# Attention block and binary convolution: sign words kept on chip, planes formed in both halves, inverse-transform sums by VectorE in 16-bit integers

**Profiler page.** The page is one execution under the profiler, slowest core; times in us unless marked ns, Lnnn a source line. Parts: engine busy times, 40 slices in busy tenths (PEclk is TensorE's granted clock), DMA queues, the critical chain, the costliest instruction groups (busy, mean ns, idle before and its releaser), DMA issues.

```text
span 1555.0 us, 31057 instructions
## 1 busy us (share of the span) xinstructions
PE 1393.4 (90%) x9100; PEld 819.2 (53%) x9100; DVE 1353.8 (87%) x2100; ACT 1107.5 (71%) x1628; POOL 808.0 (52%) x584
## 2 busy tenths in 40 slices
PE   6999999999999999999999998688888888999930
PEld 3666666666666666666666665433333333444410
DVE  5888999898899899989989998698889898778877
ACT  5888888888888888888888777345555655444437
POOL 4443454454345345444434442168988888666620
PEclk9999999999999999999999999889999999999975
DMA  6988988888888888898888999679988997899989
GB/s 200 186 204 209 220 206 209 213 203 212 215 211 207 206 220 208 208 215 199 213 215 210 223 219 223 162 247 311 300 307 302 317 302 258 275 306 315 312 303 368
DMA packets 660741, 374.74 MB, mean 241 GB/s; under 512 B 606304, under 2 KB 607200, under 8 KB 660448
## 3 DMA queue, kind: packets, MB, share of 16 engines
q1 hardware_dynamic: 660704, 374.28, 87.7%
HBM read 131.01 MB, written 92.21 MB: 144 GB/s over the span
## 4 chain that ended last, share of the span: by engine, by line
PE 56%; DVE 14%; DMA 10%; issue 8%; POOL 7%; ACT 3%; SPq 1%; DVEq 1%; POOLq 0%; ACTq 0%
PE psum L986 19%; PE psum L912 12%; PE psum L914 11%; PE psum L913 11%; DMA v_scratch<-v 7%; POOL mm L497 5%; DVE v L294 3%; DVE zb L843 3%; POOL mm L496 2%; PE psum L958 2%; DVE s_all L815 1%; DVE p L716 1%; DMA pT<-p 1%; DVE p L712 1%; DMA out<-zb 1%
## 5 line engine op out<-in xcount | busy, mean ns | idle before, releaser
L712 DVE TENSOR_SCALAR_CACHE_REDUCE p<-psum 128x1024 f32<-128x1024 f32 x256 | 312.4, 1220 | 78.5 <-PE psum L986 78.3
L986 PE MATMUL psum<-tp 128*128 128x512 f16 x1536 | 373.8, 379 | 4.3 <-POOL tp L466 4.1
L716 DVE SCALAR_TENSOR_TENSOR p<-p,rden 128x1024 bf16<-128x1024 f32 x256 | 362.4, 1416 | 4.3 <-ACT p L547 3.8
L571 ACT ACTIVATE p<-psum,shift 128x1024 f32<-128x1024 f32 x256 | 284.7, 1112 | 88.7 <-DVE p L712 88.0
L547 ACT ACTIVATE p<-p,rden 128x1024 f16<-128x1024 f32 x256 | 293.9, 1148 | 72.1 <-DVE rden L695 70.9
L480 POOL TENSOR_TENSOR y<-y 128x256 f16<-128x256 f32 x128 | 97.3, 760 | 450.1 <-DVE y L726 450.1
L912 PE MATMUL psum<-pT,g 128*128 128x256 f16 x1024 | 279.0, 272 | 22.0 <-issue 19.9
L914 PE MATMUL psum<-pT,g 128*128 128x256 f16 x1024 | 279.1, 273 | 0.0
L913 PE MATMUL psum<-pT,g 128*128 128x256 bf16 x1024 | 279.0, 273 | 0.0
L1055 PE MATMUL psum<-v,wu 128*128 128x512 fp8e4 x1152 | 257.0, 381 | 4.6 <-DVE s_all L811 4.3
L986 PEld LDWEIGHTS psum<-tp 128*128 128x128 f16 x1536 | 147.6, 98 | 163.4 <-POOL tp L466 4.6
(11 more groups left out here) (126 smaller groups left out, 2385.4 us busy)
## 6 DMA issues: line engine op xcount, KB each, us to landing
xb<-x SPq DMA_DIRECT2D x32, 1024.0 KB, 7.1
out<-zb SPq DMA_DIRECT2D x64, 512.0 KB, 4.9
x<-x SPq DMA_DIRECT2D x31, 1024.0 KB, 5.9
xb<-z_scratch SPq DMA_DIRECT2D x43, 512.0 KB, 6.5
y_scratch<-y SPq DMA_DIRECT2D x32, 512.0 KB, 2.9
yb<-y_scratch SPq DMA_DIRECT2D x32, 512.0 KB, 9.1
z_scratch<-zb SPq DMA_DIRECT2D x16, 1024.0 KB, 9.7
v_scratch<-v SPq DMA_DIRECT2D x30, 544.0 KB, 9.7
```

The source lines that it names most:

```text
L571: eng.activation(p32[:, t % 2], S[t % 2].rearrange("p a n -> p (a n)"), ACT.Exp, bias=shift[:, t % 2:t % 2 + 1], scale=SCORE_F, accum_out= ...
L712: eng.tensor_scalar(p32[:, t % 2], S[t % 2].rearrange("p a n -> p (a n)"), -SCORE_F, None, ALU.mult, ALU.min, accum_out=shift[:, t % 2:t % ...
L716: eng.scalar_tensor_tensor(p16_lo[:, nt % RING], p32[:, nt % 2], rden[:, nt % 2:nt % 2 + 1], p16[:, nt % RING, 0], op0=ALU.mult, op1=ALU.s ...
L986: last = eng.matmul(S[t % 2][:, h], tp16[:, par, 0, stat, rows], tp16[:, par, 1, mov, h * HALF:(h + 1) * HALF], start=(stat == 0 and mov = ...
```

**Starting point.**

- median of 3 runs: 1556.92 us (1556.45 to 1557.68)
- the profiled execution, its time: 1556.84 us
- its span: 1555.0 us
- busy: TensorE, VectorE, ScalarE, GpSimd: 90%, 87%, 71%, 52%
- first stage behind attention: about 1010 to 1310 us
- second stage: about 1320 to 1490 us
- last stage: about 1490 to 1555 us
- plane traffic (v_scratch), stores in the first stage: 30 transfers of 544 KB

**Computes.**

```python
# layer 0: non-local block on x (32, 256, 32, 32), IC = 128
f = softmax(theta_x @ phi_x)              # per image 1024 x 1024
y = f @ g_x
wy = conv1x1(y, Ww, bw)
z = batchnorm(wy) * gamma0 + beta0 + x
# layer 1: binary 3x3 convolution
a = sign(z)                               # forward value of _binary_act
bw = mean(abs(w)) * sign(w)               # per output channel
s = conv3x3(a, bw, padding=1)
out = batchnorm(s) * gamma1 + beta1 + z
```

**Modification.** The signs of an image's two channel halves are held as two bytes of one 16-bit word, for all 32 images, in on-chip memory. Planes are formed by VectorE from these words by 16-bit integer passes, both halves in one pass, once in the first stage and again in the second; no plane goes to memory or comes back. Bytes are offset (by 4 in a word, by 8 in a plane) and are read by TensorE as fp8; the weights are scaled by 128, and the sum that the offset adds is computed once and taken off in ScalarE's copies. Of the inverse transform, VectorE adds two banks and ScalarE's first copy in one pass into 16-bit integers, then adds ScalarE's second copy (written with both signs) in another; GpSimd has no work in these stages. The squares for the second half's variance come from ScalarE as those of the first half did. What of z is kept on chip for the last stage changes: 20 images are loaded during the second stage, into places of the words already used up, and 12 go through the ring (before: 16 kept, 5 loaded late, 11 through the ring).

```diff
-        def transform(eng, plane, par):
-            d = [img[:, par, :, 1:1 + H, k:k + W - 1:2] for k in range(4)]
-            left, right, op = ((d[0], d[2], ALU.subtract), (d[1], d[2], ALU.add),
-                               (d[2], d[1], ALU.subtract), (d[1], d[3], ALU.subtract))[plane]
-            return eng.tensor_tensor(v8[:, par, plane, :, 1:1 + H, :], left, right, op, saturate=False)
...
 # SyncE, first stage
-                if in_batch(b - 1, 0, B - 3):
-                    wait_alone(eng, v_dve, 2 * b)
-                    wait_alone(eng, v_pool, 2 * b)
-                    eng.dma_start(v_dram[b - 1], v8[:, 1 - par].rearrange("p a k h w -> p (a k h w)").bitcast(u8)).then_inc(
-                        v_stored[1 - par], 16)
+                    eng.dma_start(z_dram[b].rearrange("k p n -> p k n"), zb[:, par]).then_inc(z_stored[par], 16)
...
 # GpSimd
-                eng.tensor_tensor(mm[:, 2], mm[:, 0], mm[:, 1], ALU.add).then_inc(uv_ready[half], 1)
-                eng.tensor_tensor(mm[:, 3], mm[:, 0], mm[:, 1], ALU.subtract).then_inc(
-                    uv_ready[half], 1)
...
 # ScalarE
+            def copy_first(half, i, banks):
+                wait_count(eng, partial_ready[half], i)
+                wait_alone(eng, conv_done[half], PLANES * i + 1)
+                eng.activation(m_first, banks[PLANE_ORDER[0]], ACT.Identity, bias=m_bias[:, half, 0:1],
+                               scale=M_F).then_inc(m_copied[half], 1)
+
+            def copy_second(half, i, banks):
+                signed = m_second[:, :].rearrange("p (n e) -> p e n", e=2)
+                wait_count(eng, s_ready[half], i)
+                wait_alone(eng, conv_done[half], PLANES * i + 2)
+                eng.activation(signed[:, 0], banks[PLANE_ORDER[1]], ACT.Identity, bias=m_bias[:, half, 1:2], scale=M_F)
+                eng.activation(signed[:, 1], banks[PLANE_ORDER[1]], ACT.Identity, bias=m_bias[:, half, 2:3],
+                               scale=-M_F).then_inc(m_copied[half], 1)
...
 # VectorE
+            def results(half, i, b, bank):
+                wait_alone(eng, m_copied[half], 2 * i + 1)
+                wait_alone(eng, conv_done[half], PLANES * (i + 1))
+                wait_alone(eng, s_ready[half], i)
+                eng.scalar_tensor_tensor(
+                    partial[:, :].rearrange("p (n e) -> p e n", e=2), psum[:, bank + 2:bank + 4], M_F,
+                    m_first.unsqueeze(1).broadcast_to([P, 2, HALF]), op0=ALU.mult, op1=ALU.add,
+                    accum_out=sums[:, half, b]).then_inc(partial_ready[half], 1)
+                wait_alone(eng, partial_ready[half], i + 1)
+                wait_alone(eng, m_copied[half], 2 * i + 2)
+                eng.tensor_tensor(s_all[:, b], partial[:, :], m_second[:, :], ALU.add).then_inc(s_ready[half], 1)
...
+            def make_words(b, par):
+                wait_alone(eng, sign_ready, 4 * (b + 1))
+                eng.tensor_scalar(words[:, b], raw[:, par], 0x0707, WORD_ZERO * 0x0101, ALU.bitwise_and,
+                                  ALU.bitwise_xor).then_inc(words_ready, 1)
+
+            def make_planes(b, slot):
+                rows = words[:, b].rearrange("p (r n) -> p r n", n=2 * RUN)
+                runs = words[:, b].rearrange("p (u n) -> p u n", n=RUN)
+                even, odd = rows[:, :, 0:WJ], rows[:, :, RUN + 1:2 * RUN]
+                eng.tensor_tensor(v_inner[:, slot, 0, 1:1 + H], even, odd, ALU.add).then_inc(plane_ready, 1)
+                eng.scalar_tensor_tensor(v_inner[:, slot, 1, 1:1 + H], odd, float(PLANE_ZERO * 0x0101), even,
+                                         op0=ALU.add, op1=ALU.subtract).then_inc(plane_ready, 1)
+                eng.scalar_tensor_tensor(v_outer[:, slot, 1:1 + H].rearrange("p r q j -> p (r q) j"), runs[:, :, 1:RUN],
+                                         float(PLANE_ZERO * 0x0101), runs[:, :, 0:WJ],
+                                         op0=ALU.add, op1=ALU.subtract).then_inc(plane_ready, 1)
...
 # VectorE, first stage: z(b), results(b - 2), make_words(b), make_planes(b)
 # VectorE, second stage, image i
+                    if half == 0 and in_batch(i + 2):
+                        wait_alone(eng, conv_done[1], PLANES * (i + 1))
+                        make_planes(b - 2, (r + 1) % 2)
+                    if half == 0:
+                        results(1, i, b, 4 * (r % 2))
...
                     eng.tensor_tensor(tout[:, r], tout[:, r], z, ALU.add).then_inc(out_ready, 1)
-                    if half == 0:
-                        results(1, i, b, [psum[:, 4 * (r % 2) + a] for a in range(PLANES)])
...
 # TensorE: the moving operand, two bytes from column to column
+            def moving(slot, a, dy, c):
+                if a in (0, 3):
+                    return outer8[:, slot, dy:dy + H, int(a == 0), :, c]
+                return inner8[:, slot, a - 1, dy:dy + H, :, c]
...
-                              v[:, a, c, dy:dy + H].rearrange("p h w -> p (h w)"),
+                              moving(slot, a, dy, c),
```

More of the change, by code:

```diff
@@ L38 @@
 u8 = mybir.dt.uint8
+i8 = mybir.dt.int8
 i16 = mybir.dt.int16
+u16 = mybir.dt.uint16
 ALU = mybir.AluOpType
@@ L59 @@
 PLANE_ORDER = (1, 2, 0, 3)
[L60 to L63, removed]
+HP = H + 2
+WORD_ZERO = 4
+RUN = WJ + 1
+WORDS = H * 2 * RUN
+PLANE_ZERO = 8
+LATE_Y, LATE_X = 3, 17
+RINGED = B - LATE_Y - LATE_X
 WEIGHT_STEPS = 14
@@ L74 @@
 WY_F = 1.0 / (Y_S * WW_S)
+U_S = 2.0**7
+M_F = 2.0**10 / U_S
 def wait_count(eng, sem, value):
@@ L142, in build @@
         mean_y = sb("mean_y", [P, 2], fp32)
[L143 to L146, removed]
+        sums = sb("sums", [P, KT, B, 1], fp32)
+        squares = sb("squares", [P, KT, B, 1], fp32)
+        pivot = sb("pivot", [P, KT, 2], fp32)
+        squared = stats_y.ap().rearrange("p a s -> p (a s)").bitcast(bf16)[:, 0:N]
+        tens = sb("tens", [P, 4], u8)
+        kfold = sb("kfold", [P, KT, PLANES + 2], fp32)
+        m_bias = sb("m_bias", [P, KT, 3], fp32)
         aggr = sb("aggr", [P, KT, 2], fp32)
@@ L158, in build @@
         yb = sb("yb", [P, 2, 2, N], fp16, b1)
-        img = sb("img", [P, 2, KT, HP, WP], fp8, b1)
+        raw = sb("raw", [P, 2, WORDS], u16, b1)
         b1.close()
[L162 to L165, removed]
+        late_y = sb("late_y", [P, LATE_Y, N], fp32)
+        sb("gap1", [P, 256], u8)
+        m_second = sb("m_second", [P, N], i16)
+        sb("gap2", [P, 832], u8)
         pa = ExitStack()
@@ L202, in build @@
         yT = sb("yT", [P, 2 * NT, IC], fp16, pa)
-        pa.close()
-        s_all = sb("s_all", [P, B, N], i16)
[L207 to L217, removed]
+        ones = sb("ones", [P, 1], fp32, pa)
+        xmean = sb("xmean", [P, KT], fp32, pa)
+        xmean16 = sb("xmean16", [P, KT], fp16, pa)
+        y_shift = sb("y_shift", [P, 2], fp32, pa)
+        shift = sb("shift", [P, 2], fp32, pa)
+        den = sb("den", [P, 2], fp32, pa)
+        rden = sb("rden", [P, 2], fp32, pa)
+        pa.close()
+        partial = sb("partial", [P, N], i16)
+        sb("gap4", [P, 2048], u8)
+        m_first = wproj.ap().rearrange("p a k b i -> p (a k b i)").bitcast(fp32)[:, 0:HALF]
+        sb("gap3", [P, 1024], u8)
+        v_outer = sb("v_outer", [P, 2, HP, 2, WJ], u16)
+        v_inner = sb("v_inner", [P, 2, 2, HP, WJ], u16)
+        zb = sb("zb", [P, 2, KT, N], fp32)
+        words = sb("words", [P, B, WORDS], u16)
+        s_all = sb("s_all", [P, B, N], i16)
+        late_x = words.ap().rearrange("p b n -> p (b n)").bitcast(fp32).rearrange("p (a n) -> p a n", n=N)
+        raw8 = raw.ap().rearrange("p s n -> p (s n)").bitcast(i8).rearrange(
+            "p (s r n k) -> p s r n k", s=2, r=H, k=KT)
+        outer8 = v_outer.ap().rearrange("p s r q j -> p (s r q j)").bitcast(fp8).rearrange(
+            "p (s r q j k) -> p s r q j k", s=2, r=HP, q=2, k=KT)
+        inner8 = v_inner.ap().rearrange("p s a r j -> p (s a r j)").bitcast(fp8).rearrange(
+            "p (s a r j k) -> p s a r j k", s=2, a=2, r=HP, k=KT)
+        tens8 = tens.ap().bitcast(fp8)
         zin = xb.ap().rearrange("p a k n -> p (a k) n")
@@ L287, in wcols, with plane_banks @@
             return slice(part * TAPS * C // parts, (part + 1) * TAPS * C // parts)
-        def transform(eng, plane, par):
-            d = [img[:, par, :, 1:1 + H, k:k + W - 1:2] for k in range(4)]
-            left, right, op = ((d[0], d[2], ALU.subtract), (d[1], d[2], ALU.add),
-                               (d[2], d[1], ALU.subtract), (d[1], d[3], ALU.subtract))[plane]
-            return eng.tensor_tensor(v8[:, par, plane, :, 1:1 + H, :], left, right, op, saturate=False)
+        def plane_banks(first):
+            return [psum[:, first + PLANE_ORDER.index(a)] for a in range(PLANES)]
         def b1_turns(eng, emit, last):
             pairs(eng, 0, last, emit, peel_front=4, peel_back=last + 1 - B)
-        RINGED = B - KEPT - LATE_B - LATE_C
+        ring_images = list(range(B - RINGED, B))
```

(154 more changed lines are left out.)

154 lines of the change are left out of this document (49 added, 105 removed).

**Outcome.** New time over old: 0.9712, so faster.

The changed kernel takes 1512.7 us in the median (1511.32 to 1513.16, 4 runs), the kernel before 1557.3 us (1556.45 to 1558.16, 4 runs). The ratio is 0.9712 (95% interval 0.9695 to 0.9729): 44.6 us saved.

The account below looks back on a forecast made before the run. The prediction took VectorE to bound the first stage before the change and the second after it. Its terms, 1557 - 38 (first) + 18 (second) + 2 (offset) - 3 (last), gave 1536 us, 1514 to 1556 in 8 of 10 cases.

Parts of the forecast that it names:

- VectorE as the limit of the first stage, TensorE as that of the second, before the change: Both stages behind attention, kernel before: VectorE busy 47.9 of 50 us in the first, TensorE 50.00 of 50 in the second.
- First stage 9.5 to 8.3 us an image, 38 us saved: First stage behind attention, 32 images: lighter VectorE passes bring each image to 8.3 us, saving 1.2 x 32 = 38 us.
- VectorE's new passes: First stage, VectorE per image: PSUM pass, 16-bit sum, word pass, planes of 2048 columns; with the z passes 7.0 to 9.4 us.
- the z passes might get shorter without GpSimd: First stage, VectorE: the four z passes stay, perhaps at 0.65 us instead of 0.74 without GpSimd on the same memory.
- an undisturbed row: Basis for VectorE's new passes: 1.23 us for 1024 fp32 columns; a 16-bit pass costs at most that, perhaps half.
- Second stage 5.2 to 5.75 us an image, 18 us lost: Second stage behind attention: VectorE gains the plane passes and becomes the limit over TensorE's 5.2 us; 0.55 x 32 = 18 us lost.
- The planes' offset: Constants needed for the offset of the planes: add about 2 us to the kernel.
- The last stage: End of the kernel: fewer loads there save about 3 us.
- The sum: Whole kernel: 1557 - 38 + 18 + 2 - 3 = 1536 us.
- The plane stores: First stage, kernel before: they add waits to VectorE, which is the limit; no separate size given.

**Why the prediction was right in direction and too small.**

The main cause of the outcome is that VectorE set the pace of the first stage behind attention, and that its passes there were long because GpSimd used the same on-chip memory beside them. That stage, up to the first half's last result, fell from 313.4 to 259.7 us; the rest of the kernel together lost about 10. A plane pass of 1024 fp8 columns took 2.34 us in the mean in the kernel before, between 1.21 and 2.94. With GpSimd's planes cut to one row and all else left, it took 1.24 us and the kernel 1516.9 us, against 1558.05 us for the kernel before on the same chip. Two GpSimd passes an image added to the changed kernel, on memory that nothing else uses, took it from 1512.7 to 1601.9 us, and the stage from 8.0 to 10.8 us an image. The change takes GpSimd out of the stage and at the same time lets VectorE form all four planes in 2.33 us (both channel halves in one word), so that TensorE, busy for 49.50 of 50 us, becomes the limit. The narrower passes are needed too: four fp8 planes at the undisturbed 1.21 us would be 4.8 us in place of 2.33 and the 0.44 of the word pass, and VectorE's 7.2 us an image would be about 9.3 (an estimate from these lengths; no run tests it).

Point by point:

- **VectorE as the limit of the first stage, TensorE as that of the second, before the change: right.** With VectorE's two planes left out of the kernel before, and every store kept, it took 1509.6 us; in its second stage TensorE was busy for 50.00 of 50 us.
- **First stage 9.5 to 8.3 us an image, 38 us saved: too small; this is the step that failed.** The prediction took VectorE's new passes at about the middle of their bounds (7.0 to 9.4 us). They came out at 7.2 us (44.91 busy of 50 us, at 8.0 us an image), near the lower bound: the plain 16-bit sum of 1024 columns took 0.69 us, the word pass of 1088 took 0.44. The stage went to 8.0 us an image, close to the 7.9 that the prediction had itself as TensorE's bound. The saving was 1.5 x 32 = 48 us in the steady stage, and 53.7 us with its two ends.
- **What the prediction did not see** is why the old passes were long. It took 2.34 us as the price of a plane pass and thought that the z passes might get shorter without GpSimd (0.74 to 0.65 us). It was the other way round: the z pass, with one operand in PSUM, stayed at 0.74 us; the passes with two operands in the on-chip memory were the ones held up. The bounds for the new passes rested on an undisturbed row and so came out right in spite of that.
- **Second stage 5.2 to 5.75 us an image, 18 us lost: too large, 6.9 us measured; the second term that was off.** VectorE did become the limit, at 5.55 us an image, but not by the length of its passes: back to back these take 5.16 us, no more than TensorE's 5.18. What puts VectorE over is a wait of 0.44 us between its two result passes in each image that the kernel does in a loop (24 of 32); the prediction did not have it. And the loss counts only from about 1348 us on. Planes are made two images ahead, and TensorE kept its 5.18 us until VectorE, 0.37 us slower an image since about 1302 us, had used up that lead; the 16 images left at 0.37 us make 6 of the 6.9 us (worked out from the two timelines, not tested by a run).
- **Smaller terms.** The planes' offset was put at 2 us. The first z pass came 4.3 us later than in the kernel before, but that shows no cost of the offset: with the plane stores put back into the changed kernel it came at 1010.6 us, earlier than in the kernel before (1010.8), and with the stores left out of the kernel before, at 1016.0. The last stage was put at 3 us less; it was 1.6.
- **The sum.** Of the 23 us between 1536 and 1512.7 us, the first stage makes 16 and the second 11; the later first z pass and the last stage take back 4.
- **The plane stores** were treated as waits beside the main limit, and that was right for the kernel before: without them it took 1555.65 us (0.9988, 0.9974 to 1.0002). Once VectorE is light they matter: put back into the changed kernel they held the stage at 8.7 us an image, and it took 1529.75 and 1540.99 us.

The Trainium skill's page "VectorE: DVE Perf Modes", section "What auto-detection actually checks", gives `tensor_tensor` double rate on 16-bit contiguous data. The trace agrees: 0.69 us for 1024 columns of 16-bit integers, against 1.22 for fp32.

The Trainium skill's page "SBUF — State Buffer", section "Who interferes with whom", says that a VectorE instruction with two SBUF inputs, or in a two-port mode, and a GpSimd instruction that reads SBUF exclude one another for a whole instruction, and that one with a single SBUF input outside those modes does not contend. The runs agree: 1.21 against 2.91 us for the first kind, 0.44 against 2.13 for the word pass, and 0.74 us with and without GpSimd for the z pass. That it is GpSimd's reads and not its writes, no run here shows.

**What to carry to other kernels.**

Before a pass is priced from its mean, look at its minimum and median: 1.21 and 2.91 us for the same shape meant here that something stood beside it, and taking away the neighbour may be worth more than taking away the pass. Work handed to GpSimd is not free for VectorE where both use the on-chip memory: 4.1 us of GpSimd an image cost 2.8 us an image here, although nothing waited for it. And when several limits lie close, removing the second one can show nothing until the first is gone: the plane stores were worth nothing in the kernel before (1555.65 us without them), and about 23 us once VectorE was light.

**What was not expected of the hardware.**

- Leaving out the plane stores of the kernel before lengthened VectorE's plane passes from 2.34 to 2.84 us: with no waits left for the stores, VectorE's passes met GpSimd's in every image (the shortest took 2.28 us, against 1.21), and the freed time was used up by the contention.
- Of two passes that met, one of VectorE and one of GpSimd, the second ended behind the first by about its own undisturbed length: 0.30 us for VectorE's word pass (0.44 by itself), 0.28 for its sum of 512 columns (0.43), 1.08 for a plane pass (1.21). It goes the other way too: GpSimd's plane pass (1.89 by itself) ended 1.75 us behind VectorE's, and a GpSimd pass of 32 columns, 0.24 us at the shortest, took 1.22 beside a VectorE pass of 1.24.
- Of passes with two tensors, all 16-bit, only the plain sum gained: from 512 to 1024 columns it grew by 0.27 us (0.43 to 0.69), while the form that also adds a constant (`scalar_tensor_tensor`) grew by 0.53 us (0.68 to 1.22), and its 1.22 us for 1024 columns is that of an fp32 sum.
- With the plane stores put back into the changed kernel, the transfers of the first stage moved 375 GB/s at a share of 1.01, where the changed kernel without them (327 at 0.95) had suggested a ceiling of about 344. The kernel before already had another rate in another stage: 390 GB/s at 1.01 from 1500 to 1520 us. A share and a rate from one mix of transfers did not give the ceiling of another.
